# Attention rebuilt: one fp32r projection stage, mask rows in the stacks, a ring of six banks, every sum of probabilities a matmul

**Profiler page.** The page is one execution under the profiler, slowest core; times in us unless marked ns, Lnnn a source line. Parts: engine busy times, 40 slices in busy tenths (PEclk is TensorE's granted clock), DMA queues, the critical chain, the costliest instruction groups (busy, mean ns, idle before and its releaser), DMA issues. The chain is left out here.

```text
span 2082.0 us, 34203 instructions
## 1 busy us (share of the span) xinstructions
PE 1814.8 (87%) x11250; PEld 1252.6 (60%) x11250; DVE 1187.3 (57%) x2084; ACT 741.7 (36%) x1180; POOL 756.0 (36%) x616
## 2 busy tenths in 40 slices
PE   5999999998999999998685899999979999999700
PEld 3644446443644446444354788888879999999600
DVE  4677347663667447773476554555455555555366
ACT  2123521245123521245233212221146666666311
POOL 4101530035100440035253232111067766677475
PEclk7979999899979999799885999999999999999855
DMA  4500022000500013000521110102067777777265
GB/s 139 123 22 6 7 64 67 21 7 12 122 22 7 7 43 87 22 6 7 163 91 52 37 31 15 30 15 57 11 201 240 233 234 245 245 232 232 97 197 171
DMA packets 116550, 188.30 MB, mean 90 GB/s; under 512 B 13648, under 2 KB 73936, under 8 KB 116176
## 3 DMA queue, kind: packets, MB, share of 16 engines
q1 hardware_dynamic: 95360, 130.77, 22.2%
q0 software_dynamic: 12288, 33.60, 5.1%
q10 hardware_dynamic: 8784, 22.42, 2.8%
HBM read 131.63 MB, written 29.69 MB: 77 GB/s over the span
## 5 line engine op out<-in xcount | busy, mean ns | idle before, releaser
L671 DVE TENSOR_REDUCE tops<-mx 128x1 f32<-128x512 f32 (+3 forms) x640 | 371.1, 607 | 136.8 <-PE mx L485 73.4
L630 ACT ACTIVATE probs<-st 128x1024 f32<-128x1024 f32 (+3 forms) x320 | 272.8, 894 | 406.0 <-PE st L504 215.5
L380 POOL TENSOR_TENSOR work<-work,probs 128x1024 f32<-128x1024 f32 (+4 forms) x56 | 184.3, 3291 | 603.9 <-ACT probs L630 602.6
L482 PE MATMUL mx<-stack_k,stack_q 96*128 96x512 f32 (+3 forms) x640 | 280.4, 472 | 8.0 <-DVE tops L671 2.3
L504 PE MATMUL st<-stack_q,stack_k 98*128 98x512 f32 (+3 forms) x640 | 223.0, 421 | 11.4 <-ACT probs L630 10.7
L482 PEld LDWEIGHTS mx<-stack_k,stack_q 96*128 96x128 f32 x640 | 129.1, 204 | 132.6 <-DVE tops L671 94.7
L524 PE MATMUL pv<-probs,v_g 128*32 128x256 f32 (+3 forms) x2176 | 168.7, 401 | 18.0 <-DVE ctx L705 10.1
L504 PEld LDWEIGHTS st<-stack_q,stack_k 98*128 98x128 f32 x640 | 121.5, 202 | 78.8 <-ACT probs L630 45.9
L1446 PE MATMUL e_gu<-e_xgT,e_wg 128*128 128x256 f32 (+1 forms) x1152 | 152.4, 282 | 6.0 <-POOL e_wu L1411 6.0
L1446 PEld LDWEIGHTS e_gu<-e_xgT,e_wg 128*128 128x128 f32 (+1 forms) x1152 | 144.9, 181 | 9.1 <-issue 6.3
L1446 PE MATMUL e_gu<-e_xgT,e_wu 128*128 128x256 f32 (+1 forms) x1152 | 150.3, 279 | 0.0
(11 more groups left out here) (188 smaller groups left out, 2828.1 us busy)
## 6 DMA issues: line engine op xcount, KB each, us to landing
e_wg_raw<-in_w_gate SPq DMA_DIRECT2D x32, 704.0 KB, 4.4
e_wu_raw<-in_w_up SPq DMA_DIRECT2D x32, 704.0 KB, 5.8
y_scratch<-e_y ACTq DMA_DIRECT2D x32, 512.0 KB, 6.3
e_wd_raw<-in_w_down SPq DMA_DIRECT2D x31, 512.0 KB, 4.9
stack_q<-hilo_q SPq DMA_DIRECT2D x96, 128.0 KB, 2.3
stack_k<-hilo_k SPq DMA_DIRECT2D x96, 128.0 KB, 2.4
e_wd_raw<-in_w_down SPq DMA_DIRECT2D x32, 192.0 KB, 6.0
a_x<-in_x SPq DMA_DIRECT2D x16, 256.0 KB, 3.5
```

The costliest lines, as they stand in the source:

```text
L380: eng.tensor_tensor(own, own, probs[s % 2][:, heads, q0:QC], ALU.add).then_inc(summed[by], 1)
L482: last = pe.matmul(mx[:, use % 2, 0:w], stack[0][j][0:M_ROW, qt * P:(qt + 1) * P], stack[1][j][0:M_ROW, kc * QC:kc * QC + w], start=True, ...
L630: act.activation(probs[s % 2][:, heads, q0:QC], st[:, heads, q0:QC], ACT.Exp, scale=scale).then_inc(exp_done, 1)
L671: dve.tensor_reduce(tops[:, qt, j, kc:kc + 1], mx[:, state["use"] % 2, 0:w], AX.X, ALU.max).then_inc(mx_free, 1)
```

**Old kernel.**

| What | Value |
|---|---|
| Median of three runs | 2081.11 us (2080.74 to 2082.59) |
| Span of the profiled execution | 2082.0 us |
| TensorE busy, matmuls | 1814.8 us, 87% |
| VectorE busy | 1187.3 us, 57% |
| ScalarE busy | 741.7 us, 36% |
| GpSimd busy | 756.0 us, 36% |
| GpSimd's additions of probabilities | 184.3 us in 56 instructions |
| ScalarE's exponentials, before | 272.8 us in 320 instructions |
| TensorE busy in the first pass, 40 to 100 us | 58.65 us, granted clock 0.98 |
| TensorE busy in the first pass, 100 to 150 us | 47.18 us, granted clock 0.76 |
| TensorE busy in the first pass, 150 to 225 us | 73.26 us, granted clock 1.00 |
| TensorE busy in the first pass, 225 to 270 us | 40.53 us, granted clock 0.96 |

**Reference program.**

```python
q = (x @ w_q.T).reshape(Bc, Tc, H, D).transpose(0, 2, 1, 3)
k = (x @ w_k.T).reshape(Bc, Tc, H, D).transpose(0, 2, 1, 3)
v = (x @ w_v.T).reshape(Bc, Tc, H, D).transpose(0, 2, 1, 3)
q = _rope(q)
k = _rope(k)
scores = jnp.einsum('bhqd,bhkd->bhqk', q, k) * SCALE
tok_mask = _token_mask(Tc)        # causal in blocks of 64 tokens
scores = jnp.where(tok_mask[None, None], scores, -jnp.inf)
attn = jax.nn.softmax(scores, axis=-1)
ctx = jnp.einsum('bhqk,bhkd->bhqd', attn, v)
ctx = ctx.transpose(0, 2, 1, 3).reshape(Bc, Tc, Cc)
return ctx @ w_o.T
...
x = x + _layernorm(_L0_attn_ref(_layernorm(x, axis=-1), ...), axis=-1)
x = x + _layernorm(_L0_ffn_ref(_layernorm(x, axis=-1), ...), axis=-1)
```

**Patch.** The two functions become `project` and a new `attention`, both written out without loops on the engines.

- `project` makes q, k and v of all 16 heads in one stage. Weights and normalised x are split into hi and lo parts, and each product is three fp32r matmuls. Rotation is a DMA that swaps the halves of the partitions, then VectorE and GpSimd multiply. The split q and k go to DRAM, v stays in SBUF.
- `attention` loads the stacks from DRAM, k of two groups at a time. The mask is 16 more rows of the stacks, so that the separate mask matmuls are gone.
- Six banks are given out in turn to scores, maxima and transposed maxima. The list of the order spreads the maxima of later blocks (across groups) over the steps of earlier ones.
- Exponentials are one instruction for each head and step; four buffers hold probabilities. The sum of every step is a matmul: `added` is empty.

```diff
+def project(nc, signals, x_dram, identity_dram, weights, cos_dram, sin_dram, score_rows, heads_dram, rows_dram,
+            ident, neg_half, v):
+    NB = QT
+    UNITS = [(s, g) for s in range(2) for g in range(NG)]
+    NU = len(UNITS)
+    N = NQ * NU
+    BANKS, RING = 4, 3
+    TURN_AT = (3, 4, 5, 6)
...
+            def swap_halves(slot):
+                r = slot % RING
+                sp.wait_ge(raw_copied, slot + 1)
+                if slot >= RING:
+                    sp.wait_ge(sin_done, slot - RING + 1)
+                for to in (0, HALF):
+                    sp.dma_start(rot[to:to + HALF, r], raw[HALF - to:P - to, r]).then_inc(rot_in[r], 16)
+            def store_heads(slot):
+                c, (s, g) = slot // NU, UNITS[slot % NU]
+                sp.wait_ge(head_split, slot + 1)
+                for part in range(2):
+                    sp.dma_start(heads_dram["qk"[s]][part, g * P:(g + 1) * P, c * QC:(c + 1) * QC],
+                                 hilo[:, slot % RING, part].bitcast(F32)).then_inc(heads_out[slot % RING], 16)
...
+            for q in range(NQ):
+                if q:
+                    sp.wait_ge(rows_out, 16 * q)
+                sp.dma_start(rows[:], score_rows[:, q * QC:(q + 1) * QC]).then_inc(rows_in, 16)
+                sp.wait_ge(rows_copied, q + 1)
+                sp.dma_start(rows_dram[:, q * QC:(q + 1) * QC], rows_r[:].bitcast(F32)).then_inc(rows_out, 16)
+            sp.wait_ge(rows_out, 16 * NQ)
...
+                pool.tensor_tensor(by_cos[:, slot % 2], raw[:, slot % RING], cos[:, c * QC:(c + 1) * QC],
+                                   ALU.mult).then_inc(cos_done, 1)
...
+            def heads(slot):
+                c, (s, g) = slot // NU, UNITS[slot % NU]
+                if slot % NU == 0:
+                    pe.wait_ge(x_split, NB * (c + 1))
+                if c == 0:
+                    pe.wait_ge(w_split, s * NG + g + 1)
+                if slot >= BANKS:
+                    pe.wait_ge(raw_copied, slot - BANKS + 1)
+                for k in range(KC):
+                    for part, (of_w, of_x) in enumerate(PRODUCTS):
+                        last = pe.matmul(qk[:, slot % BANKS], w[s][:, of_w, k, g * P:(g + 1) * P],
+                                         xh[c % 2][:, of_x, k], start=(k == 0 and part == 0),
+                                         stop=(k == KC - 1 and part == 2))
+                last.then_inc(projected, 1)
...
+            def values(n):
+                c, t = divmod(n, NB)
+                if n >= 2:
+                    pe.wait_ge(v_copied, n - 1)
+                if n == 0:
+                    pe.wait_ge(w_split, 3 * NG)
+                for k in range(KC):
+                    for part, (of_w, of_x) in enumerate(PRODUCTS):
+                        last = pe.matmul(vb[:, n % 2], xh[c % 2][:, of_x, k, t * P:(t + 1) * P], w[2][:, of_w, k],
+                                         start=(k == 0 and part == 0), stop=(k == KC - 1 and part == 2))
+                last.then_inc(v_projected, 1)
...
+            for slot in range(N):
+                heads(slot)
+                if tile_of(slot) is not None:
+                    turn(tile_of(slot))
+                if slot % NU == NU - 1:
+                    for t in range(NB):
+                        values(slot // NU * NB + t)
...
+            def copy_raw(slot):
+                act.wait_ge(projected, slot + 1)
+                if slot >= RING:
+                    act.wait_ge(cos_done, slot - RING + 1)
+                    act.wait_ge(rot_in[slot % RING], 2 * uses(slot))
+                act.copy(raw[:, slot % RING], qk[:, slot % BANKS]).then_inc(raw_copied, 1)
+            def heads_hi(slot):
+                act.wait_ge(roped_done, slot + 1)
+                if slot >= RING:
+                    act.wait_ge(heads_out[slot % RING], 2 * uses(slot))
+                act.copy(hilo[:, slot % RING, 0], roped[:, slot % 2]).then_inc(head_hi, 1)
...
+            def rope(slot):
+                r, c = slot % RING, slot // NU
+                if slot == 0:
+                    dve.wait_ge(tables_in, 32)
+                if slot == NU:
+                    dve.wait_ge(tables_in, 64)
+                dve.wait_ge(rot_in[r], 32 * (slot // RING + 1))
+                dve.tensor_tensor(rot[:, r], rot[:, r], sin[:, c * QC:(c + 1) * QC], ALU.mult).then_inc(sin_done, 1)
+                dve.wait_ge(sin_done, slot + 1)
+                dve.wait_ge(cos_done, slot + 1)
+                if slot >= 2:
+                    dve.wait_ge(head_split, slot - 1)
+                dve.tensor_tensor(roped[:, slot % 2], rot[:, r], by_cos[:, slot % 2], ALU.add).then_inc(roped_done, 1)
+            def heads_lo(slot):
+                of = hilo[:, slot % RING]
+                dve.wait_ge(head_hi, slot + 1)
+                dve.tensor_tensor(of[:, 1], roped[:, slot % 2], of[:, 0], ALU.subtract).then_inc(head_split, 1)
...
+def attention_order(steps, units, first_step):
+    TURN_STEPS, BEFORE = 3, 24
+    cost = [u[4] + 70 for u in units]
+    blocks = NG * NQ
+    last_unit = [max(n for n, u in enumerate(units) if u[0] == b) for b in range(blocks)]
+    total = list(itertools.accumulate(cost))
+    order, n, spent = [], 0, 0
+    waiting = []
     def unit():
...
+        nonlocal n, spent
+        order.append(("max", n))
+        spent += cost[n]
+        if n in last_unit:
+            order.append(("negmax", last_unit.index(n)))
+            waiting.append(last_unit.index(n))
+        n += 1
+    while n <= last_unit[0]:
+        unit()
+    for _ in range(4):
+        unit()
+    order.append(("turn", waiting.pop(0)))
+    while n < last_unit[0] + 1 + BEFORE:
+        unit()
+    for s, (b, i, kt, q0) in enumerate(steps):
+        rate = max((total[last_unit[later]] - spent) / max(1, first_step[later] - TURN_STEPS - s)
+                   for later in range(b + 1, blocks)) if b + 1 < blocks else 0
+        goal = spent + rate
+        turn_now = list(waiting)
+        waiting.clear()
+        for j in range(HG):
+            order.append(("scores", s, j))
+            if j == 1:
+                order.extend(("turn", t) for t in turn_now)
+            while n < len(units) and spent < goal - rate * (HG - 1 - j) / HG - cost[n] / 2:
+                unit()
+        if s:
+            order.append(("values", s - 1))
+            if steps[s - 1][0] != b:
+                order.append(("normalise", steps[s - 1][0]))
+    order.append(("values", len(steps) - 1))
+    order.append(("normalise", blocks - 1))
+    assert n == len(units) and not waiting
...
+def attention(nc, signals, heads_dram, rows_dram, v, ctx_dram, ident):
...
+    RING, PROBS, AFTER_ADDS = 6, 4, 4
+    added = [[] for _ in blocks]
+    assert all(len(a) != 1 for a in added)
+    bank_of, use_of, uses = {}, {}, {"exp": 0, "max": 0}
+    taken_by = [None] * RING
+    freed_before = {}
+    for what, *at in order:
+        if what in ("scores", "max", "turn"):
+            key, by = (what, *at), "exp" if what == "scores" else "max"
+            bank = len(bank_of) % RING
+            freed_before[key] = taken_by[bank]
+            uses[by] += 1
+            bank_of[key], use_of[key] = bank, uses[by]
+            taken_by[bank] = (by, uses[by])
...
+        ring = m.ps("ring", [P, RING, QC])
+        pv, den = m.ps("pv", [P, QC]), m.ps("den", [P, QC])
...
+        def load_stack(eng, s, g, c):
+            to, parts, ready = ((qst, (0, 0, 1), q_in), (kst[g % 2], (0, 1, 0), k_in[g % 2]))[s]
+            cols = slice(c * QC, (c + 1) * QC)
+            for r, part in enumerate(parts):
+                eng.dma_start(to[r * D:(r + 1) * D, :, cols].bitcast(F32),
+                              heads_dram["qk"[s]][part, g * P:(g + 1) * P, cols].rearrange("(e j) t -> e j t", j=HG))\
+                    .then_inc(ready[c], 16)
+        def load_rows(eng, to, n, cols, at, ready):
+            w = cols.stop - cols.start
+            eng.dma_start(to[MASK_ROW:MASK_ROW + n, :, cols].bitcast(F32),
+                          rows_dram[at:at + n, cols].rearrange("r (o t) -> r o t", o=1).to_broadcast([n, HG, w]))\
+                .then_inc(ready, 16)
...
+            def bank_free(*key):
+                if freed_before[key]:
+                    by, use = freed_before[key]
+                    pe.wait_ge(exp_done if by == "exp" else max_done, use)
+                return ring[:, bank_of[key]]
...
+                out = bank_free("max", n)
+                pe.matmul(out[:, 0:w], qst[0:M_ROWS, j, qt * P:(qt + 1) * P],
+                          kst[g % 2][0:M_ROWS, j, kc * QC:kc * QC + w], start=True, stop=True).then_inc(max_ready, 1)
...
+            def scores(s, j):
+                b, i, kt, q0 = steps[s]
+                g, qc = blocks[b]
+                if i == 0 and j == 0:
+                    pe.wait_ge(max_rows_in, 64 * (b + 1))
+                out = bank_free("scores", s, j)
```

(187 more changed lines are left out.)

724 lines of the change are left out of this document (302 added, 422 removed).

**Predicted.** TensorE was taken to bound the steps: projections 200 to 210 us, then attention about 600 (matmuls 550, start 35 to 40, waits 15 to 25), ending near 805 in place of 990, later stages unchanged: 1,896 us, range 1,855 to 1,955.

**Outcome.** Run time went down by 4.7%.

The changed kernel takes 1984.18 us (median of four runs, 1980.15 to 1984.72) where the kernel before takes 2080.93: ratio 0.953, 95% interval 0.9517 to 0.9544. It is 97 us faster; 185 had been forecast, and the time lies above the range. The profiled execution of after, 1978.4 us, is the fastest of its four; against the 2082.0 of before it shows 103.6 us less.

A forecast was written before the change was run, and what follows sets the result against it.

The forecast's parts named there:

- the attention part ending near 805 us: Whole attention part, projections included: forecast to end near 805 us in place of 990, later stages unchanged.
- The direction, and TensorE as the pace of the steps: Whole kernel: faster, at a chance of 0.94; in attention, TensorE sets the pace once the steps run.
- The stage of projections, 200 to 210 us: New projection stage: fp32r matmuls 146 us, transposes 15, first loads 20, tail of stores and row transfers some 20.
- the 181 of the sum: Projection stage before its tail: matmuls 146 us, transposes 15 and first loads 20.
- Loads and first maxima, 35 to 40 us: Attention ahead of its steps: 44 maxima at about 0.65 us and the first loads take 35 to 40 us.
- The steps, about 565 us: Attention steps: TensorE's matmuls and waits, within about 600 us for the stage including 35 to 40 ahead of the steps.
- the term for waits for banks and at the edges of blocks, 15 to 25 us: Attention stage: time added to the matmuls for waiting on banks and at block edges, 15 to 25 us.
- the sum of matmuls: Attention on TensorE: scores 135 us, maxima 135, values and sums about 260; 550 with changes between kinds of matmul.
- GpSimd's additions, listed under what the change removes, as a hold on ScalarE: Near the old attention part's end: GpSimd's additions hold ScalarE, which holds TensorE, 1.63 us in one wait; the change removes them.
- The rival, a ring that makes TensorE wait in turn for VectorE and ScalarE, 5.5 us a step: Attention steps: 5.5 us in place of 3.9, part ending near 1,110, kernel at 2,200 us; slower was given 0.05.

**Why the prediction fell short.**

**The main cause of the measured gain is that maxima no longer hold TensorE in the steps of the attention: scores and maxima share six banks in one ring.** With the same six banks split in two for maxima and four for scores, as before the change, the new kernel took 2063.1 us: 79 of the 97 us are gone. Its steps take 712.2 us, where the changed kernel's take 628.1 and those of the kernel before took 710.7, and the weight loads of maxima wait 143.5 us for VectorE in place of 14.5. The other 20 us of the gain were won ahead of the steps. The ring is not alone in it: with four banks in the ring the new kernel took 2058.0, 74 more; looking only one block ahead when the maxima are spread cost 39 us (2022.8), putting the mask matmuls back 38 (2021.8). These overlap, their sum being more than the gain. The split was run with the list of the order made for the shared ring, and the kernel before was not run with a shared ring, so that what the ring is worth without the other changes is not shown. The sums as matmuls are no gain: with part of them back on GpSimd the new kernel took 1957.9 us, 26 less, and the old kernel with all sums as matmuls took 2099.5, 18 more.

The forecast was 1,896 us (1,855 to 1,955), with the attention part ending near 805 us; it ended at 887.2.

- *The direction, and TensorE as the pace of the steps.* Right. In the long blocks after the change TensorE is busy for 61 of 63 us; VectorE for 40, ScalarE for 31.
- *The stage of projections, 200 to 210 us.* Right in its sum, 206, in part by luck: the matmuls were done at 174.6, sooner than the 181 of the sum, and the stores with the chain of mask rows behind them took 31 us in place of 20.
- *Loads and first maxima, 35 to 40 us.* The mechanism was right, the size not: 53.2. The first stacks share the queues with some 10 MB of loads (186 GB/s over the 53.2 us), much of them for later, and the first maximum rows land 17.6 us after their issue. With the mask rows stored during the projections and the second group's k stack loaded later, the first maximum rows landed 11.0 us after their issue, and the kernel took 1952.8 us.
- *The steps, about 565 us. This is the step that failed: 628.* What failed in it is the term for waits for banks and at the edges of blocks, 15 to 25 us; the sum of matmuls was mis-sized by little. From the rows of after, 112 full steps at 2.98 us, the shorter ones, and about 0.23 us for each of 600 maxima among them give an estimate of 557. (A full step with four maxima runs from 391.34 to 395.27 in the timeline, 3.93 us, so one of full width costs (3.93 - 2.98) / 4 = 0.24, narrower ones less.) The forecast had 550, some 540 of it in the steps, the rest for the maxima ahead of them. The other 71 are the waits. 22 of these are two holes at group edges, where ScalarE issues twelve transfers and its exponentials stop; with that reload spread over later blocks the kernel took 1962.2 us. This was in the change to be read, and was not priced. Of the remaining 49 or so, some 38 lie in the second step of a block: in the eleven blocks with maxima and eight or more steps it takes 5.8 to 9.3 us from score to score, where a full step with four maxima takes 3.93 (part of it is work, as the transposes of maxima fall there). In one of 9.0 us, from 363.04 on, TensorE waits 0.87 us for the exponentials, which come behind ScalarE's copy of the finished values and three issues of transfers, then 0.98 and 0.52 for VectorE's maxima, which come behind the normalising of the block before. No run took these waits away, so that their share by cause stays open.
- *GpSimd's additions, listed under what the change removes, as a hold on ScalarE.* The wait that was read, 1.63 us, was real, but the matmuls put in place of the additions cost TensorE more: the 26 and 18 us above.
- *The rival, a ring that makes TensorE wait in turn for VectorE and ScalarE, 5.5 us a step.* It did not come: a full step with four maxima takes 3.93 us. Its sum was off as well: 1.6 us more in each of 160 steps are 256, which end the part near 1,061 us in place of the 1,110 given, and the kernel near 2,150. With only four banks the kernel took 2058.0 us.

The two repairs that were measured, 31 us at the start and 22 at the edges, would, if they add (not tried together), bring 1984 to about 1931, inside the forecast range; 35 us would still be missing from the 1,896.

**What to carry to other kernels.**

When two streams of short results leave TensorE for two readers, try one ring of banks that they share in the order of issue, with as many banks as can be had: here a fixed split of the same six cost 79 us and a shared ring of four 74. Before an engine is given transfers to issue, add up the issue time of the burst and ask what stands behind it in that engine's order and behind its bytes in the queues: moving the burst to another issuer moved the hole, spreading it removed it. Work on an idle slow engine can be worth keeping: 36 additions of 4.6 us on GpSimd took some 35 us of sums off TensorE, and 26 of these were gained.

**What the hardware showed beyond what was expected.**

With part of the sums as additions on GpSimd, three of VectorE's 16 casts of 128x16 elements took 3,694 to 3,697 ns, the other 13 174 to 176; without additions all 16 took 174 to 176. The three are those that began while an addition had long to run: each began 0.87 us into one and ended 0.03 us after it. One of them in that run's timeline, with TensorE's transposes, which waited for what follows the cast:

```profile
388.57 4.53 POOL L627 TENSOR_TENSOR sums<-sums,probs 128x2048 f32<-128x2048 f32 x1 [2.03 <-ACT probs L720]
...
389.44 3.70 DVE L764 CAST negmax_hi<-negmax 128x16 fp32r<-128x16 f32 x1
...
393.58 0.63 PE L657 MATMUL ring<-ident,negmax_spread 128*128 128x128 f32 x4 [2.81 <-DVE negmax_spread L769]
```

VectorE's maxima, read from PSUM, kept their 609 ns. The Trainium skill, SBUF — State Buffer, "Terms", tells of a pair of ports that VectorE and GpSimd take exclusively for a whole instruction. The three casts and the 13 others fit it; that it is the ports and nothing else that held them, no run isolated.
